# Shared expert's pieces cut into halves and shared out anew over the stages behind the threshold search

### Which function is being tuned?

```python
scores = jax.nn.sigmoid(h @ gate_w.T)                 # h: 2048 x 256, 16 experts
cap = math.ceil(T / E * TOP_K)                        # 256
topk_score, topk_ids = jax.lax.top_k(scores.T, cap)
xin = h[topk_ids]
up = jnp.einsum('ecd,efd->ecf', xin, up_w) + up_b[:, None, :]
g = jnp.einsum('ecd,efd->ecf', xin, gw) + gb[:, None, :]
eo = jax.nn.silu(g) * up
eo = jnp.einsum('ecf,edf->ecd', eo, down_w) + down_b[:, None, :]
flat = (eo * topk_score[..., None]).reshape(-1, Dm)
out = jnp.zeros_like(h).at[topk_ids.reshape(-1)].add(flat)
shared = jax.nn.silu(jnp.einsum('bsd,fd->bsf', x, sh_gate_w)) * jnp.einsum('bsd,fd->bsf', x, sh_up_w)
shared = jnp.einsum('bsf,df->bsd', shared, sh_down_w)
return out + shared
```

### Which lines change?

The pieces of the stages behind the search are listed as halves (two matmuls of 512 columns, or four of 256). The cuts give the stages three, five, two, four and four halves; before, they had two, four, two, six and four. VectorE takes a result where its second half stands. The search itself keeps one half per round.

```diff
-        SEARCH = ROUNDS // 2
         TAKEN = (ROUNDS - 1 - 3) // 2 + 1
 
-        PLACES, LISTS, IDS, REST = (PIECES[i:j] for i, j in ((SEARCH, SEARCH + 1), (SEARCH + 1, SEARCH + 3), (SEARCH + 3, SEARCH + 4), (SEARCH + 4, None)))
+        HALVES = [(kind, m, half) for kind, m in PIECES for half in range(2)]
+        CUTS = (ROUNDS, ROUNDS + 3, ROUNDS + 8, ROUNDS + 10, len(HALVES) - 4, len(HALVES))
+        PLACES, LISTS, IDS, REST, LAST = (HALVES[i:j] for i, j in zip(CUTS, CUTS[1:]))
...
-            def take(pieces):
-                for kind, m in pieces:
-                    hidden_units(m) if kind == "gate_up" else output(m)
+            def take(halves):
+                for kind, m, half in halves:
+                    if half == 1:
+                        hidden_units(m) if kind == "gate_up" else output(m)
...
-                    take([PIECES[done]])
+                    take([(*PIECES[done], 1)])
...
-            take(PIECES[TAKEN:SEARCH])
+            take(HALVES[2 * TAKEN:ROUNDS])
...
-            take(REST[:-2])
+            take(REST)
...
-            take(REST[-2:])
+            take(LAST)
...
-            def make(pieces, *halves):
-                for kind, m in pieces:
-                    (gate_up if kind == "gate_up" else down)(m, *halves)
+            def make(halves):
+                for kind, m, half in halves:
+                    (gate_up if kind == "gate_up" else down)(m, [half])
...
-                make([PIECES[r // 2]], [r % 2])
+                make(HALVES[r:r + 1])
...
-            make(REST[:-2])
+            make(REST)
...
-            make(REST[-2:])
+            make(LAST)
```

### What did one profiled run look like?

The page is one execution under the profiler, slowest core; times in us unless marked ns, Lnnn a source line. Parts: engine busy times, 40 slices in busy tenths (PEclk is TensorE's granted clock), DMA queues, the critical chain, the costliest instruction groups (busy, mean ns, idle before and its releaser), DMA issues. The chain is left out here.

```text
span 750.8 us, 10983 instructions
## 1 busy us (share of the span) xinstructions
PE 611.3 (81%) x3533; PEld 467.1 (62%) x3533; DVE 610.9 (81%) x2418; ACT 353.3 (47%) x570; POOL 115.7 (15%) x112
## 2 busy tenths in 40 slices
PE   5598877557577017887999899999999999999994
PEld 3373433222222003575566558999999999999994
DVE  7589999999998989795777734888888888888882
ACT  5652553413323027656100013776776666767661
POOL 3000000000000000100000012333333333334321
PEclk9988999967879558999999999999999999999998
DMA  7332324052000072101600005666666666666411
GB/s 276 65 49 62 52 49 64 3 93 31 8 5 0 0 281 92 41 17 66 222 28 29 15 29 217 211 215 211 205 204 205 205 210 219 230 227 230 121 22 22
DMA packets 65992, 85.06 MB, mean 113 GB/s; under 512 B 42670, under 2 KB 55086, under 8 KB 59406
## 3 DMA queue, kind: packets, MB, share of 16 engines
q1 hardware_dynamic: 59790, 75.70, 31.7%
q0 software_dynamic: 6144, 8.65, 5.9%
HBM read 70.63 MB, written 13.71 MB: 112 GB/s over the span
## 5 line engine op out<-in xcount | busy, mean ns | idle before, releaser
L1480 PE MATMUL gps<-xgT,wt 128*128 128x256 f32 x768 | 113.0, 283 | 1.7 <-PEq L1122 1.7
L1480 PE MATMUL ups<-xgT,wt 128*128 128x256 f32 x768 | 113.0, 283 | 0.0
L1480 PEld LDWEIGHTS gps<-xgT,wt 128*128 128x128 f32 x768 | 101.2, 192 | 2.0 <-issue 2.0
L1480 PEld LDWEIGHTS ups<-xgT,wt 128*128 128x128 f32 x768 | 101.3, 192 | 0.0
L1534 ACT ACTIVATE silE<-gps,bT 128x256 f32<-128x256 f32 x128 | 60.8, 475 | 81.3 <-PE gps L1480 80.7
L1487 PE MATMUL ops<-wt,hidE 128*128 128x256 f32 x768 | 98.2, 284 | 0.0
L1487 PEld LDWEIGHTS ops<-wt,hidE 128*128 128x128 f32 x768 | 93.9, 190 | 0.1
L1574 DVE SCALAR_TENSOR_TENSOR hidden_full<-ups,bT,silE 128x256 f32<-128x256 f32 x128 | 61.7, 482 | 29.9 <-PE ups L1480 22.1
L472 DVE TENSOR_TENSOR_SCAN rows<-upper,entry_ring,dist 128x33 f32<-128x33 f32 x286 | 79.8, 279 | 6.6 <-DMA dist<-distances 1.5
L1455 POOL DMA_INDIRECT out_x<-sout,ids x32 | 56.0, 1751 | 177.2 <-DVE sout L1594 172.3
L1113 POOL DMA_INDIRECT xg<-token_rows,ids x32 | 47.4, 1482 | 151.0 <-issue 133.5
(11 more groups left out here) (294 smaller groups left out, 1044.3 us busy)
## 6 DMA issues: line engine op xcount, KB each, us to landing
wn<-w_experts SPq DMA_DIRECT2D x27, 1024.0 KB, 7.2
raw<-w_experts SPq DMA_DIRECT2D x21, 1024.0 KB, 7.3
distances<-root SPq DMA_DIRECT2D x32, 128.0 KB, 2.4
dist<-distances SPq DMA_DIRECT2D x16, 256.0 KB, 4.7
X<-x SPq DMA_DIRECT2D x4, 512.0 KB, 6.7
C<-in_C SPq DMA_DIRECT2D x1, 2048.0 KB, 13.8
token_rows<-wn SPq DMA_DIRECT2D x1, 2048.0 KB, 8.1
out_x<-sout SPq DMA_DIRECT2D x8, 256.0 KB, 2.1
```

The costliest lines, as they stand in the source:

```text
L1480: last = nc.tensor.matmul(ps[n % turn][:, :], wt[k][:, w, at:at + P], xgT[k][:, x, kc * CAP:(kc + 1) * CAP], start=(kc == 0 and i == 0), s ...
```

### What were the times without the change?

| | before |
|---|---|
| time, median of 3 runs | 754.73 us (752.97 to 757.51) |
| the profiled execution's own time | 752.55 us |
| its span in the profile | 750.8 us |
| PE busy | 611.3 us (81% of the span) |
| DVE busy | 610.9 us (81%) |
| ACT busy | 353.3 us (47%) |
| PE share of the chain that ended last | 38% |
| stretch from the search's end to the first expert's matmul | 411.66 to 457.55 us |

### What happened to the run time?

New time over old: 0.9953, so close to no change.

The change took 751.51 us (median of 13 runs, 749.04 to 754.53); the kernel before, run beside it, took 755.18 us (752.73 to 759.08). The ratio is 0.9953 with an interval of 0.9937 to 0.997, so a gain of 2.3 to 4.8 us; the medians differ by 3.7.

A forecast was written before the change was run, and what follows sets the result against it. TensorE ends the path in the relay and the experts, so only its idle time or pace can be won. Waits of 2.9 us plus pace of 0.9 us made 3.8 us, giving 751.1 us, range 749.0 to 753.6.

The forecast's parts named there:

- Waits won: TensorE behind the search: the 0.81 us wait for positions goes and 2.1 of the 2.73 us for tables, 2.9 us.
- The half ahead of the transposes: One half fills TensorE's 0.81 us wait for positions; VectorE's chain slips about 0.8 us, tables ready near 427.25.
- Pace of the list matmuls: The 32 list matmuls, 5.33 us, should take about 4.0 us at full clock; counted as 0.9 us won.
- The rivals: In the filled-wait run: store or VectorE's work slows the list matmuls; they stay at 5.3 us, stretch 45.9 us.
- Passed on to the end: Nearly all of the 3.8 us reaches the kernel's end, since TensorE is full through the experts.
- The gather: First expert's tokens land near 442.7, before the two pieces ahead of their use end near 443.5 to 444.5.
- strongest way to no gain: The gather meets the output's stores and lands 4 us later, TensorE waits over 3 us before its transposes: 755.6 us.

### Why the forecast of 751.1 us held

The kernel took 751.5 us where it had taken 755.2. The main cause: TensorE, which ends the path in this relay with VectorE and in the experts behind it, waits 1.0 us and not 2.7 for VectorE's one-hot tables, because two more halves of the shared expert's work, 3.4 us, stand ahead of the tables' first use (eight behind the search and not six). That pays twice: in less idle time, and in a granted clock of 1.00 over the list matmuls behind the wait, where it had been 0.68. From the search's end to the first expert's matmul the trace shows 45.89 us before and 41.48 after.

| kernel | halves per stage | wait for positions | wait for tables | 32 list matmuls | stretch | ratio to before |
|---|---|---|---|---|---|---|
| before | 2, 4, 2, 6, 4 | 0.81 | 2.73 | 5.33 | 45.89 | 1 |
| the change | 3, 5, 2, 4, 4 | none | 1.02 | 3.67 | 41.48 | 0.9953, 0.9929 |
| before, wait filled with matmuls that nobody reads | 2, 4, 2, 6, 4 | 0.81 | 1.11 | 3.67 | 44.23 | 0.9963 |
| only the half ahead of the transposes | 3, 3, 2, 6, 4 | none | 4.44 | 5.23 | 46.49 | 1.0007 |
| whole pieces moved | 2, 6, 2, 4, 4 | 0.81 | none | 3.66 | 41.31 | 0.9922, 0.9907 |
| the change, its wait filled in the same way | 3, 5, 2, 4, 4 | none | 0.20 | 3.67 | 41.46 | 0.9924 |

Times are in us, from one trace each. Where there are two ratios, the kernel was measured on two occasions, and its second trace gave the same stretch to 0.02 us. The stages are, in order, positions, tables, lists, gather and last; the list matmuls stand at the end of the tables' stage and are the first to use the tables.

**Waits won, forecast 2.9 us.** The forecast let the 0.81 us wait for the positions go and 2.1 us of the 2.73 for the tables. They came to 2.5: the 0.81 us, and 1.71 of the 2.73. The term was over-sized by 0.4 us. I had taken a half as 1.8 us, from the 3.68 us of a piece; back to back, pieces start 3.43 to 3.46 us apart (425.45 to 428.91), because a record's duration overlaps the next start. So the five halves ahead of the tables ended sooner than forecast (8.8 us behind the transposes, not 9.0) and left a wait of 1.02 us, not 0.6, although the tables slipped by only 0.7 us and not 0.8. Spacing of starts is the right price of queued matmuls, not their duration.

**The half ahead of the transposes** (the one that fills the wait for the positions). The forecast booked its 0.81 us as won, and the slip that it brings as part of the later wait. Taken alone it wins nothing: with only that half moved the stretch grew to 46.49 us, and with whole pieces moved and that half left out it was 41.31 us, against 41.48 with the change. Starting VectorE's tables 0.7 us later costs what the filled wait had given. The whole gain is that of work moved ahead of the tables; cutting the pieces into halves was not needed for it.

**Pace of the list matmuls, forecast 0.9 us.** The forecast was that they speed up from 5.33 us because the clock no longer falls. It gave 1.66 us. The mechanism was right and the size too small, since I had discounted it and had put their time at full clock at 4.0 us; it was 3.67. The forecast also took the clock to be 0.50 all through them; it was 0.50 for a part and 0.68 on average. The run that filled the wait before with matmuls whose results nobody reads, and moved nothing, took the list matmuls to 3.67 us and the stretch down by 1.66 us: this isolates the term. The rivals, contention with the output's store or with VectorE, fall with it, since the store still moved 139 GB/s beside them and VectorE still did its 1.20 us of work. With only the half ahead of the transposes moved, the wait grew to 4.44 us and the clock stood at 0.50 (1.2 GHz) at the matmuls' start, with no DMA beside it; they took 5.23 us, so the longer wait didn't cost more at this point than the one of 2.73 us. The Trainium skill, page "TensorE: Matmul & The Clock Gate", section "HAM oscillation — how this bites in real kernels", describes such a case: idle stretches between bursts of matmuls let the clock fall, and keeping TensorE supplied avoids it. There the idle stretches are waits for DMA. Here the granted clock fell with a wait for VectorE, to 0.68 over these matmuls behind 2.73 us of waiting, and it was 1.00 behind 1.02. In its section "Wait — 56ns, not 53.3ns?" the page puts the spacing of warm matmuls at N ÷ 2.4 GHz plus about 2.5 ns, by which an estimate for 256 columns is 109 ns; the trace agrees with it, as 32 matmuls in 3.67 us with the last one lasting 0.27 are 110 ns apart.

**Passed on to the end.** The forecast was that nearly all of the gain reaches the end, and so it did: the experts took 293.25 us before and 293.26 after.

**The gather.** The forecast's strongest way to no gain was that the gathered tokens meet the output's store and come too late, now that less work stands in front of their use. They did not meet it: the store was issued at 441.91, ahead of the first gather at 443.56. The forecast gave the tokens 0.8 to 1.8 us to spare. In the trace they landed 3.2 to 3.6 us after their issue at 445.14, so by 448.7, and were used at 449.12; TensorE's weight load waited 0.4 us for them while the last piece in front still ran. This was closer than forecast. Over the five traces in which work was moved ahead of the tables the landing took 3.0 to 3.7 us and the weight load waited in three (twice with the change, once with whole pieces, 0.4 to 0.5 us). The matmuls on the tokens started 6.95 us behind the start of the two pieces in front in all five, so the wait cost nothing yet; this margin is the next limit for either kernel.

**Sum.** Forecast 3.8 us, measured 4.4 in the stretch and 3.7 (2.3 to 4.8) in the medians. The two wrong sizes had opposite signs, -0.4 and +0.8 us, and partly cancelled. That the time came within 0.4 us of the forecast is partly luck, as single executions spread over 5.5 us (the change) and 6.4 us (the kernel before).

**Open.** Whole pieces were 2.2 us faster than the change on the same chip (748.66 against 750.83 us), while their stretches differ by 0.16 us. Scatter of the medians alone is an unlikely account: of the change's 19 executions 11 took longer than the slowest of the 11 of whole pieces (751.08 us). The part ahead of the search's end lasted 413.98 to 418.06 us in the three traces of the change's order, with and without the filled wait, and 412.41 and 412.94 in the two of whole pieces, though it runs the same operations; this points there, but why it should differ isn't shown. With the change's remaining wait filled the ratio was 0.9924, which separates neither explanation. A clock that falls in this wait in some executions was argued, and isn't shown. The medians of whole pieces gained 5.7 and 6.7 us, where the stretch gives 4.6, so 1 to 2 us of that gain is not accounted for.

### What carries over to other kernels?

When a busy engine's filler work is shared out between the waits of a relay, put it where the longest wait is, and charge each piece that stands in front of the other engine's start with the delay that it brings: it comes back as a later wait. Look whether the matmuls behind a long TensorE wait ran at the lower clock, and if they did, price the wait at its length plus what they lost (here 2.73 and 1.66 us). Where the part of the program ahead of the change scatters by more than the effect, compare the stretch between two fixed instructions in the traces, and read the medians beside it.

### What did the runs show of the hardware?

- In the kernel before, TensorE stood still for 2.73 us, until 426.43. The granted clock was 1.00 through the wait itself and fell to 0.50 only in the list matmuls behind it; the rows below are the wait, the matmuls' start and their end; between them, from 428 to 430 us, it was 0.50, and it rose again before the last of them. So the wait's own clock doesn't tell what it costs. Behind waits of 0.81 us for the positions and of 1.02 and 1.11 us for the tables the granted clock was 1.00.

```profile
423.50:426.40 2.90, 0.20 (x1) 0.00 (x0) 2.87 (x3) 0.00 (x0) 0.00 (x0) 1.00 0.00 0
426.40:428.00 1.60, 1.57 (x11) 1.27 (x12) 1.23 (x2) 0.00 (x0) 0.00 (x0) 0.73 0.00 0
430.00:432.00 2.00, 2.00 (x15) 1.54 (x13) 0.20 (x1) 0.00 (x0) 0.00 (x0) 0.86 0.00 0
```

- The part ahead of the search's end, with the same instructions, took 411.66 us in one execution and 418.06 in another, 1.6% apart, while the experts' part stayed within 293.21 to 293.32 us in all eight traces.
- The two gathers of the first expert's tokens landed 2.9 to 3.7 us after their issue over the eight traces.
